# A GNN layer on one core: 16 rows per partition, 4 MB adjacency tiles, and a share of the work on GpSimd

## The edit

Each partition holds 16 consecutive rows of a block instead of 4, so the 128 rows of a row tile lie 512 KB apart in adj instead of 128 KB; x and out move 4 KB per partition and block instead of 1 KB. A row tile of adj is one load of 4 MB, with one counter for the whole tile, and only the last tile is loaded in five pieces. GpSimd centres two quarters of x and makes the low halves of six of the eight parts. In the steady loop the first group of every fourth row tile (1 group in 16) is copied out of PSUM by ScalarE, multiplied by GpSimd, and summed by ScalarE.

```diff
-    R = 4
+    R = 16
     NB = N // (P * R)
-    HALVES = 2
-    HC = N // HALVES
+    NT = NB * R
+    SLOTS = 4
+    NI = NT // SLOTS
+    RB = R // SLOTS
...
+    OFF = 1
+    DG = SLOTS * NG - 1
     NQ = 4
...
+    POOL_Q = 2
+    POOL_PARTS = PARTS * (NQ - 1)
+    LAST_LOADS = [(0, 2 * GC), (2 * GC, GC), (3 * GC, GC // 2), (3 * GC + GC // 2, GC // 4), (N - GC // 4, GC // 4)]
+    LAST = [(0, GC, 0), (GC, GC, 0)] + [(c, w, i) for i, (c, w) in enumerate(LAST_LOADS) if i > 0]
...
-        adj_rows = sb("adj_rows", [P, R, N], fp32)
+        adj_rows = sb("adj_rows", [P, SLOTS, N], fp32)
...
+        def half_of(n):
+            return 0 if n == 0 else (n + 1) % 2
+        def used_by_dve(m):
+            return m + 1 if m < OFF * NG else m
...
-            def load(b, r, half):
-                sp.dma_start(adj_rows[:, r, half * HC:(half + 1) * HC],
-                             adj_v[b, r, :, half * HC:(half + 1) * HC]).then_inc(adj_loaded[r][half], 16)
-            def slot_free(b, r, half):
-                sp.wait_ge(gram_used, (b - 1) * GPB + (r * NG + (half + 1) * (HC // GC) + 1))
+            def load(b, r):
+                sp.dma_start(adj_rows[:, r % SLOTS, :], adj_v[b, r, :, :]).then_inc(adj_loaded[r % SLOTS], 16)
+            def slot_free(b, r):
+                rounds = b * RB + (r // SLOTS - 1)
+                k = r % SLOTS
+                if k == OFF:
+                    sp.wait_ge(out_ready, b * R + (r - SLOTS + 1))
+                else:
+                    sp.wait_ge(gram_used, rounds * DG + used_by_dve(k * NG + NG - 1))
             for q in range(NQ):
                 sp.dma_start(base[:, q * QB:(q + 1) * QB, :], x_v[:, q * QB:(q + 1) * QB, :]).then_inc(x_loaded[q], 16)
             for r in range(R):
-                for half in range(HALVES):
-                    load(0, r, half)
+                if r >= SLOTS:
+                    slot_free(0, r)
+                load(0, r)
             with sp.Fori(1, NB - 1) as b:
                 for r in range(R):
-                    for half in range(HALVES):
-                        slot_free(b, r, half)
-                        load(b, r, half)
+                    slot_free(b, r)
+                    load(b, r)
             for r in range(R - 1):
-                for half in range(HALVES):
-                    slot_free(NB - 1, r, half)
-                    load(NB - 1, r, half)
-            for i, (c, w) in enumerate(LAST):
-                if c % HC == 0:
-                    slot_free(NB - 1, R - 1, c // HC)
-                sp.dma_start(adj_rows[:, R - 1, c:c + w],
+                slot_free(NB - 1, r)
+                load(NB - 1, r)
+            slot_free(NB - 1, R - 1)
+            for i, (c, w) in enumerate(LAST_LOADS):
+                sp.dma_start(adj_rows[:, SLOTS - 1, c:c + w],
                              adj_v[NB - 1, R - 1, :, c:c + w]).then_inc(last_loaded[i], 16)
...
+            for q in range(NQ - POOL_Q, NQ):
+                x_q = base[:, q * QB:(q + 1) * QB, :].rearrange("p b (r d) -> p (b r) d", r=R)
+                pool.wait_ge(x_loaded[q], 16)
+                pool.wait_ge(mean_ready, q - (NQ - POOL_Q) + 1)
+                mean_q = mean[:, q - (NQ - POOL_Q), :].unsqueeze(2).to_broadcast([P, QT, D])
+                nc.gpsimd.tensor_tensor(h[:, q, :, :], mean_q, x_q, ALU.subtract).then_inc(pool_centred, 1)
+            for part in range(POOL_PARTS):
+                q, k = part // PARTS, part % PARTS
+                pool.wait_ge(high_ready, part + 1)
+                h_k = h[:, q, k * PT:(k + 1) * PT, :]
+                hi = hilo[:, part % 2, :, 0, :]
+                lo = hilo[:, part % 2, :, 1, :]
+                nc.gpsimd.tensor_tensor(lo, h_k, hi, ALU.subtract).then_inc(pool_split, 1)
+            pool.wait_ge(pool_split, POOL_PARTS)
...
+                if q == NQ - 1:
+                    pool.wait_ge(dve_split, PARTS)
...
+            with pool.Fori(0, NI) as i:
+                a = adj_rows[:, OFF, 0:GC]
+                pool.wait_ge(adj_loaded[OFF], i * 16 + 16)
+                pool.wait_ge(gram_copied, i + 1)
+                nc.gpsimd.tensor_tensor(a, a, spare[:, :], ALU.mult).then_inc(product_ready, 1)
...
+            def mean_for_pool(q):
+                x_q = base[:, q * QB:(q + 1) * QB, :].rearrange("p b (r d) -> p (b r) d", r=R)
+                m = mean[:, q - (NQ - POOL_Q), :]
+                dve.wait_ge(x_loaded[q], 16)
+                chain(nc.vector.reduce_sum(total(q), x_q, AX.X))
+                nc.vector.tensor_single_scalar(m, total(q), 1.0 / D, ALU.mult).then_inc(mean_ready, 1)
...
+            nc.vector.memset(warm[:, :], 1.0).then_inc(warm_ready, 1)
             centre(0)
+            mean_for_pool(2)
             centre(1)
+            mean_for_pool(3)
             half_variance(0)
-            for q in range(NQ):
+            half_variance(1)
+            for q in range(NQ - 1):
+                normalise(q)
+                for part in range(q * PARTS, (q + 1) * PARTS):
+                    high(part).then_inc(high_ready, 1)
                 if q + 2 < NQ:
-                    centre(q + 2)
-                if q + 1 < NQ:
-                    half_variance(q + 1)
-                normalise(q)
...
+            normalise(NQ - 1)
+            for part in range(POOL_PARTS, PARTS * NQ):
+                split(part)
+            def sum_columns(k, half, c, w, accum):
+                a = adj_rows[:, k, c:c + w]
+                return nc.vector.scalar_tensor_tensor(out=a, in0=a, scalar=1.0, in1=gram[:, half, c % GC:c % GC + w],
+                                                      op0=ALU.mult, op1=ALU.mult, accum_out=accum)
+            def sum_group(i, k, g, half):
+                dve.wait_ge(gram_ready, i * (SLOTS * NG) + (k * NG + g + 1))
+                accum = partial[:, i * SLOTS + k, g:g + 1]
+                sum_columns(k, half, g * GC, GC, accum).then_inc(gram_used, 1)
+            dve.wait_ge(adj_loaded[0], 16)
+            sum_group(0, 0, 0, half_of(0))
+            with dve.Fori(0, NI - 1) as i:
+                for k in range(SLOTS):
+                    for g in range(1, NG):
+                        if k == OFF and g == 1:
+                            dve.wait_ge(adj_loaded[k], i * 16 + 16)
+                        sum_group(i, k, g, half_of(NG + g))
+                    if k + 1 < SLOTS and k + 1 != OFF:
+                        dve.wait_ge(adj_loaded[k + 1], i * 16 + 16)
+                        sum_group(i, k + 1, 0, half_of(NG))
+                    elif k + 1 == SLOTS:
+                        dve.wait_ge(adj_loaded[0], i * 16 + 32)
+                        sum_group(i + 1, 0, 0, half_of(NG))
+            for k in range(SLOTS - 1):
+                if k > 0:
+                    dve.wait_ge(adj_loaded[k], NI * 16)
                 for g in range(NG):
-                    if g * GC % HC == 0:
-                        dve.wait_ge(adj_loaded[r][g * GC // HC], b * 16 + 16)
-                    dve.wait_ge(gram_ready, b * GPB + (r * NG + g + 1))
-                    sum_columns(b, r, g * GC, GC, g).then_inc(gram_used, 1)
-            with dve.Fori(0, NB - 1) as b:
-                for r in range(R):
-                    sum_row_tile(b, r)
-            for r in range(R - 1):
-                sum_row_tile(NB - 1, r)
-            for i, (c, w) in enumerate(LAST):
-                dve.wait_ge(last_loaded[i], 16)
-                dve.wait_ge(gram_ready, (NB - 1) * GPB + (R - 1) * NG + c // GC + 1)
-                sum_columns(NB - 1, R - 1, c, w, i).then_inc(gram_used, 1)
-            dve.wait_ge(gram_used, NB * GPB + len(LAST) - NG + 1)
...
+            def half_free(i, m):
+                m -= 2
+                i, m = i + m // (SLOTS * NG), m % (SLOTS * NG)
+                if m == OFF * NG:
+                    pe.wait_ge(gram_copied, i + 1)
+                else:
+                    pe.wait_ge(gram_used, i * DG + used_by_dve(m))
...
+            pe.wait_ge(ident_ready, 1)
+            for n in range(2 * UQ):
+                transpose(n)
+            pe.wait_ge(squares_summed, NQ)
+            pe.wait_ge(weights_ready, 1)
+            gram_group(0, 0, half_of(0))
+            for n in range(2 * UQ, NU):
+                transpose(n)
+            pe.wait_ge(gram_used, 1)
+            gram_group(0, 1, half_of(1))
+            pe.wait_ge(hT_ready, NU)
+            def rest_and_next(i, k, last):
+                for g in range(2, NG):
+                    half_free(i, k * NG + g)
+                    gram_group(k % 2, g, half_of(NG + g))
+                if not last:
+                    pe.wait_ge(weights_ready, i * SLOTS + (k + 2))
+                    for g in range(2):
+                        half_free(i, (k + 1) * NG + g)
+                        gram_group((k + 1) % 2, g, half_of(NG + g))
+            with pe.Fori(0, NI - 1) as i:
+                for k in range(SLOTS):
+                    rest_and_next(i, k, False)
+            for k in range(SLOTS):
```

(247 more changed lines are left out.)

52 lines of the change are left out of this document (19 added, 33 removed).

## What the kernel has to compute

```python
def _layernorm(x, axis=-1, eps=1e-05):
    m = jnp.mean(x, axis=axis, keepdims=True)
    v = jnp.var(x, axis=axis, keepdims=True)
    return (x - m) / jnp.sqrt(v + eps)

def reference(x, adj, L0_gnn_t):            # x: 8192 x 64, adj: 8192 x 8192, float32
    ...
    h = jnp.maximum(_layernorm(x, axis=-1), 0.0)
    Ax = adj @ h
    outer = 0.01 * jnp.sum(h * Ax, axis=1, keepdims=True)
    return x + 1.0 - 0.1 * h - outer
```

## Baseline

| | |
|---|---|
| median of 3 runs | 649.96 us |
| span of the profiled execution | 649.4 us |
| VectorE busy | 608.5 us (94%) |
| TensorE busy | 552.2 us (85%) |
| ScalarE busy | 138.1 us (21%) |
| GpSimd busy | 14.5 us (2%) |
| moved by DMA | 272.69 MB, mean 420 GB/s |
| adj product and sum of 2048 columns (line 224, VectorE, x258 with the shorter pieces) | 576.3 us busy, 2269 ns each |
| its idle time, most of it ended by a load of adj | 33.2 us |

### One profiled run, no edit

One profiled execution on the slowest core, in us unless ns is written; L12 is line 12 of the kernel. 1 busy time (PEld: TensorE's weight loads), 2 busy tenths in 40 slices (PEclk: granted clock), 3 DMA queues, 4 the chain that ended last, 5 costly groups with the idle time before them and its releaser, 6 DMA issues.

```text
span 649.4 us, 7119 instructions
## 1 busy us (share of the span) xinstructions
PE 552.2 (85%) x2112; PEld 375.9 (58%) x2112; DVE 608.5 (94%) x569; ACT 138.1 (21%) x410; POOL 14.5 (2%) x14
## 2 busy tenths in 40 slices
PE   0589999999999999999999998888888888888886
PEld 0466666666666666666666666555555565655554
DVE  7989999999999999999999999899899989989988
ACT  3431221122112211221122112212212112112110
POOL 0071000000000000000000000000000000000000
PEclk9899999999999999999999999999999999999999
DMA  8999999999999999999999999999999999999994
GB/s 329 430 430 424 430 428 427 429 431 428 427 430 428 431 428 427 429 429 429 426 432 428 429 430 426 429 431 427 428 431 428 428 429 428 430 430 427 426 425 186
DMA packets 23572, 272.69 MB, mean 420 GB/s; under 512 B 2576, under 2 KB 6672, under 8 KB 7056
## 3 DMA queue, kind: packets, MB, share of 16 engines
q1 hardware_dynamic: 21120, 270.54, 98.0%
q10 hardware_dynamic: 2448, 2.10, 0.9%
HBM read 270.53 MB, written 2.10 MB: 420 GB/s over the span
## 4 chain that ended last, share of the span: by engine, by line
DMA 37%; PE 30%; DVE 18%; issue 13%; DVEq 1%; ACT 0%; SPq 0%
DMA adj_rows<-adj 36%; PE gram L261 29%; DVE adj_rows L224 14%; DVE h L175 1%; DVE total L174 1%; DVE half_var L180 1%; DVEq L224 1%; DVE h L199 1%; PE gram L288 1%; DMA base<-x 1%; DVE hilo L209 1%; ACT hT L321 0%; DVE hilo L208 0%; DVEq L233 0%; DVEq L236 0%
## 5 line engine op out<-in xcount | busy, mean ns | idle before, releaser
L224 DVE SCALAR_TENSOR_TENSOR adj_rows<-adj_rows,gram 128x2048 f32<-128x2048 f32 (+1 forms) x258 | 576.3, 2269 | 33.2 <-DMA adj_rows<-adj 20.0
L261 PE MATMUL gram<-hT,weights 128*128 128x512 f32 x2048 | 540.6, 406 | 68.0 <-DVE adj_rows L224 58.6
L261 PEld LDWEIGHTS gram<-hT,weights 128*128 128x128 f32 x2048 | 365.0, 188 | 243.2 <-DVE adj_rows L224 123.0
L326 ACT CAST weights<-hT 128x128 fp32r (+1 forms) x64 | 26.9, 421 | 379.4 <-PE gram L261 379.4
L347 ACT ACTIVATE unread<-partial 128x4 f32 (+1 forms) x64 | 13.1, 205 | 98.3 <-DVE adj_rows L224 94.8
L288 PE MATMUL gram<-ident,hilo 128*128 128x128 f32 x64 | 12.1, 367 | 24.3 <-DVE hilo L209 24.3
L327 ACT CAST weights<-hT 64x128 fp32r (+1 forms) x64 | 26.9, 420 | 0.7
L328 ACT CAST weights<-hT 64x128 fp32r (+1 forms) x64 | 26.9, 420 | 0.7
L288 PEld LDWEIGHTS gram<-ident,hilo 128*128 128x128 f32 x64 | 11.0, 194 | 25.0 <-issue 17.6
L351 ACT ACTIVATE base<-base,outer (+1 forms) x64 | 22.3, 349 | 7.9 <-ACT unread L347 0.3
L224 DVE DVE_READ_ACCUMULATOR adj_rows<-adj_rows,gram (+1 forms) x258 | 21.3, 83 | 0.0
(11 more groups left out here) (15 smaller groups left out, 8.3 us busy)
## 6 DMA issues: line engine op xcount, KB each, us to landing
adj_rows<-adj SPq DMA_DIRECT2D x126, 2048.0 KB, 29.1
adj_rows<-adj SPq DMA_DIRECT2D x3, 1024.0 KB, 32.4
base<-x SPq DMA_DIRECT2D x4, 512.0 KB, 6.0
out<-base ACTq DMA_DIRECT2D x15, 128.0 KB, 9.2
adj_rows<-adj SPq DMA_DIRECT2D x1, 512.0 KB, 33.2
adj_rows<-adj SPq DMA_DIRECT2D x2, 256.0 KB, 33.0
out<-base ACTq DMA_DIRECT2D x1, 96.0 KB, 4.9
out<-base ACTq DMA_DIRECT2D x1, 32.0 KB, 1.5
```

Of the source, the lines that this page charges most:

```text
L224: return nc.vector.scalar_tensor_tensor(out=a, in0=a, scalar=1.0, in1=gram[:, c // GC % 2, c % GC:c % GC + w], op0=ALU.mult, op1=ALU.mult, ...
L261: ins = nc.tensor.matmul(gram[:, g % 2, k * BANK:(k + 1) * BANK], weights[:, r % 2, s, :], hT[:, c:c + BANK], start=(s == 0), stop=(s == 1))
L326: nc.scalar.copy(weights[:, r % 2, 0, :], rows[:, b, r, :])
```

## Expected

The prediction took the adj stream, its DMA engines fully busy at 428 GB/s, to bound the kernel. 650 + 4.5 (end) - 0.7 (rows of x) - 1.8 (fewer, longer loads) = 652 us, between 644 and 656.

## On the chip

The edit cost 1.8% of the run time.

| | before | after |
|---|---|---|
| median | 649.87 us | 661.59 us (661.32 to 662.41) |
| ratio to before | | 1.0185, 95% interval 1.0171 to 1.0200 |
| span of the profiled execution | 649.4 us | 659.6 us |
| VectorE busy | 608.5 us | 578.8 us |
| GpSimd busy | 14.5 us | 100.7 us |

The account below looks back on a forecast made before the run.

Parts of the forecast that it names:

- The direction: Whole kernel: slower, 652 us; chance 0.50 for slower by over 0.2%, 0.11 for within 0.2%.
- gaps in the stream of adj: Start of the kernel: the first slot is freed just in time, so no time was added for the adj stream.
- The terms that it did count: Plus 4.5 us at the end, minus 0.7 at the start for x, minus 1.8 for fewer, longer loads.
- The bound: Whole kernel: the adj stream at 428 GB/s sets the time; most work taken off VectorE lies off the path.
- a preparation shorter by about 4 us brings that to 44 to 45 us, just in time: Start: the first tile's fourth group, which frees the whole slot, ran 46.32 to 48.6 us before and moves about 4 us earlier.
- The end: Tile 63, with one counter for 4 MB, leaves four groups instead of two at 633.3 us: plus 4.5 us.
- The rate: Adj stream: half as many loads with longer rows spare some 1 to 2 us, counted as 1.8.
- longer rows of x: Start of the kernel: 4 KB rows of x save about 0.7 us.
- The forecast's rival: Adj stream: 32 KB rows 512 KB apart reach 432 GB/s, 6 us less, about 647 us; chance of faster by over 0.2%: 0.39.

## Review

### Why the prediction was wrong

The forecast was 652 us, slower by 2; it is 661.6, slower by 11.7. The direction was right, but by luck. The whole loss comes from gaps in the stream of adj, which the forecast put at nothing. The terms that it did count measured 4.6 us more at the end, 4.3 less by the rate and 0.6 less before 30 us: by these alone the kernel would have come out level with the one before.

**The bound was read right.** The stream of adj sets the time, and work taken off VectorE lies off the path: VectorE's busy time fell by 29.7 us and the kernel got slower. GpSimd's groups left VectorE waiting for TensorE: it waited 48.3 us in all, and 4.5 us when VectorE took all groups again.

**The step that failed** is "a preparation shorter by about 4 us brings that to 44 to 45 us, just in time": the forecast had the first of the four 4 MB slots free again before the stream had filled them all. It came free at 53.9 us; the stream ran dry near 47 us and lost 7.7 us up to 56 us and 2.9 us more up to 100 us. The preparation had become longer, not shorter: the first adj product started at 41.52 us instead of 36.86. The main cause of the measured outcome is that GpSimd now began x + 1 - 0.1 h while VectorE still split the last quarter of x into its high and low halves: VectorE's two masks (0.43 us each before) took 2.32 and 2.57 us, its two subtractions (0.69 us each) 1.41 and 1.40 us. With GpSimd's start moved behind the last split and nothing else changed, they were back at 0.43 and 0.69 us, and the kernel took 654.93 us, 6.7 less. The first refill of a slot went out 6.3 us earlier there, 5.4 by the earlier start of the adj products and 1.0 by VectorE's wait for TensorE before its second group, 2.34 instead of 3.30 us. In the changed kernel TensorE had stood idle for 4.2 us up to 37.72 us, waiting for the slow splits, and its granted clock was 0.50, the lower level of 1.2 GHz, from 38 to 46 us; with the later start it was 1.00 from 30 to 46 us.

Even without this collision the 4 us were not there. With GpSimd's later start the adj products began at 36.16 us, 0.7 us earlier than before, and the first refill at 47.72 us still left a gap of 2.9 us. Both timelines show where the rest went: five operations on 16 elements per partition ran beside GpSimd's new share of the preparation and took 5.5 us in all instead of 0.9, and VectorE stood idle for 1.5 us until the third quarter of x had landed, whose mean it now takes early for GpSimd. No run undid these two alone, so their price is read from the timelines and not tested. The forecast names no row for its 4 us and puts no price on VectorE working beside GpSimd.

The Trainium skill bears on the collision: "SBUF — State Buffer", section "Who interferes with whom", says that VectorE and GpSimd share a pair of SBUF ports as an exclusive lock, that a VectorE operation with two SBUF inputs contends with a GpSimd one that reads SBUF, that a `tensor_scalar` in its two-port mode contends too, and that an operation with one SBUF input outside those modes does not. The trace agrees: the mask that started at 33.91 us ended at 36.23, just after GpSimd's addition (33.60 to 35.94), while the adj product, with its other input in PSUM, took 2.27 us beside GpSimd's work. That the two engines collide is shown by the run with GpSimd's later start; that the lock is the reason is argued, as no row names the mode in which the masks ran.

**A second hold on the stream was not seen.** The slot that GpSimd's product uses, the second of the four, is loaded again only after GpSimd's product, ScalarE's sum and the output row. With VectorE taking these groups again and nothing else changed, the kernel took 659.08 us, 2.5 less. With loads and releases of half a row tile alone the time came down only to 660.23 us: the first gap got shorter, a second one lasted until the output row of this slot was written at 65.4 us, and together they cost 10.4 us again. With GpSimd's later start and half-tile loads the kernel took 652.96 us, and with the share gone as well 650.23, the time of the kernel before (650.36 beside it).

**The end was sized right.** The forecast said that the last but one row tile, now one load, would leave four groups to do after it landed instead of two. It does start as a whole; 20.7 us follow it instead of 16.1, plus 4.6 us where 4.5 had been forecast. Half-tile loads brought this back to 16.5.

**The rate was under-sized, and it was not the spacing.** The forecast gave 1 to 2 us to fewer loads with longer rows, and 0.7 us to longer rows of x, which no run shows; 432 instead of 429 GB/s is worth 4.3 us on the 268.4 MB of adj. The forecast's rival, a kernel of 647 us because longer rows further apart stream at 432 GB/s, had its rate come true, but the gaps and the longer end cost 15.2 us. The kernel before with 4 MB loads alone also streamed at 432, with rows 128 KB apart, and took 654.71 us. The Trainium skill, "SBUF — State Buffer", section "The DMA setup-cost knee", advises the largest single transfer one can make for work bound by DMA. The rate agrees (432 against 429 GB/s), but the time went the other way (654.71 against 650.48 us).

### What to carry to other kernels

Before work is moved to GpSimd, look at which VectorE operations will run beside it: those with one input in PSUM kept their time here, while masks, subtractions with both inputs in SBUF, and most of the small operations beside GpSimd took two to seven times as long. In a kernel bound by a stream, judge a new helper by when it gives its buffer back, not by the busy time it takes off an engine with slack. A larger load raised the rate a little here (432 against 429 GB/s), but it lands and is released later; count both ends of the stream before trading.

### What the runs showed of the hardware

- A VectorE operation of 0.17 us on 16 elements per partition (the scaling of the half variance) took 1.21 us beside GpSimd's subtractions, while a reduction of 1,024 elements from PSUM beside the same work kept its 1.22 us, and a reciprocal of 16 elements in SBUF its 0.25 us.
- Loads of 4 MB in rows of 32 KB streamed at 432 GB/s and loads of 2 MB in rows of 16 KB at 428 to 429, in all eight kernels, whether the rows were 128 or 512 KB apart.
- The gaps do not add: with half-tile loads the first refill went out 4.1 us earlier (49.93 instead of 54.04), but the stream up to 100 us still lost about as much (10.4 instead of 10.6 us), as the release of the next slot came to set it.
